# A graph block in three passes over a 4096 x 4096 matrix: when row sums are taken, when a block's accumulator is read, and when the experts' weights are loaded

**Trace summary.** How to read it: one execution, slowest core, us unless ns; L and a number is a source line. 1 busy time by engine, 2 the same in 40 slices (tenths; PEclk the granted TensorE clock), 3 DMA queues, 4 the chain that set the end, 5 groups by cost and what they waited for, 6 DMA issues and landing times.

```text
span 1124.8 us, 18850 instructions
## 1 busy us (share of the span) xinstructions
PE 1043.1 (93%) x5566; PEld 564.5 (50%) x5566; DVE 635.7 (57%) x1509; ACT 518.5 (46%) x786; POOL 238.8 (21%) x360
## 2 busy tenths in 40 slices
PE   3799999999969999999999999879999999999977
PEld 1244444444435555556565555535565555655534
DVE  5777878876356677776867676523332333323333
ACT  4654666665336465553636453314243342333423
POOL 0421222221111433424242422410100001010010
PEclk9988999999989999999999999989999999999989
DMA  9999999998797667494948556254736547374200
GB/s 373 417 417 387 377 395 389 391 392 349 293 414 264 224 226 294 154 351 144 367 154 328 212 218 207 75 170 156 245 118 228 163 163 243 119 234 147 86 9 10
DMA packets 75698, 278.46 MB, mean 248 GB/s; under 512 B 8464, under 2 KB 8464, under 8 KB 75280
## 3 DMA queue, kind: packets, MB, share of 16 engines
q1 hardware_dynamic: 74304, 270.57, 65.3%
q10 hardware_dynamic: 720, 5.38, 1.2%
q0 software_dynamic: 640, 2.10, 0.5%
HBM read 208.80 MB, written 69.21 MB: 247 GB/s over the span
## 4 chain that ended last, share of the span: by engine, by line
PE 72%; DMA 10%; issue 6%; ACT 6%; DVE 2%; SPq 1%; POOL 1%; ACTq 0%; DVEq 0%; POOLq 0%
PE b_ps L382 34%; PE acc_ps L382 34%; DMA ring<-adj_dram 9%; DMA saved_halves<-halves 1%; PE tr_ps L382 1%; PE b_ps L582 1%; ACT L900 1%; PE tr_ps L405 1%; ACT wide L910 1%; ACT halves L311 1%; ACT wide L900 1%; DVE union L319 1%; ACT wide L970 0%; ACT L913 0%; ACT union L311 0%
## 5 line engine op out<-in xcount | busy, mean ns | idle before, releaser
L382 PE MATMUL acc_ps<-ring,feat 128*128 128x512 f16 x768 | 184.7, 383 | 6.7 <-DVE feat L1188 5.9
L319 DVE TENSOR_TENSOR halves<-ring,halves 128x1024 f16<-128x1024 f32 x128 | 154.0, 1232 | 55.9 <-ACT halves L311 55.6
L311 ACT ACTIVATE halves<-ring 128x1024 f16<-128x1024 f32 x128 | 130.8, 1049 | 69.4 <-DMA ring<-adj_dram 40.0
L1356 DVE SCALAR_TENSOR_TENSOR x<-b_ps,gate,x 128x128 f32 (+1 forms) x256 | 72.1, 344 | 157.3 <-PE b_ps L382 157.3
L382 PEld LDWEIGHTS acc_ps<-ring,feat 128*128 128x128 f16 x768 | 75.5, 100 | 94.0 <-issue 20.0
L382 PE MATMUL acc_ps<-halves,feat 128*128 128x512 f16 x384 | 93.5, 395 | 24.5 <-DVE halves L319 16.4
L319 DVE TENSOR_TENSOR union<-ring,union 128x1024 f16<-128x1024 f32 x64 | 87.3, 1381 | 31.3 <-ACT union L311 31.2
L382 PE MATMUL b_ps<-wide,par 128*128 128x512 f32 x192 | 101.2, 609 | 4.1 <-ACT wide L970 2.0
L382 PE MATMUL acc_ps<-halves,sup 128*128 128x512 f16 x384 | 94.1, 393 | 4.1 <-ACT z_t L801 2.7
L382 PEld LDWEIGHTS b_ps<-par,wide 128*128 128x128 f32 x640 | 79.9, 191 | 35.0 <-issue 18.9
L382 PE MATMUL b_ps<-par,wide 128*128 128x128 f32 x640 | 88.2, 281 | 2.7 <-DVE x L1356 1.8
(11 more groups left out here) (188 smaller groups left out, 1523.0 us busy)
## 6 DMA issues: line engine op xcount, KB each, us to landing
ring<-adj_dram SPq DMA_DIRECT2D x192, 512.0 KB, 6.9
ring<-saved_halves SPq DMA_DIRECT2D x192, 512.0 KB, 4.7
saved_halves<-halves SPq DMA_DIRECT2D x88, 512.0 KB, 7.0
saved_halves<-union SPq DMA_DIRECT2D x40, 512.0 KB, 6.4
side<-x_dram SPq DMA_DIRECT2D x4, 512.0 KB, 6.4
out_dram<-x POOLq DMA_DIRECT2D x8, 256.0 KB, 3.7
x<-x_dram ACTq DMA_DIRECT2D x1, 1792.0 KB, 15.5
par<-par_dram ACTq DMA_DIRECT2D x1, 1666.5 KB, 10.3
```

Of the source, the lines that this page charges most:

```text
L311: nc.scalar.activation(buffer(ph, q)[:, 0], ring[:, q % SLOTS], ACT.Copy).then_inc(hi_done, 1)
L319: dve.tensor_tensor(buffer(ph, q)[:, 1], ring[:, q % SLOTS], buffer(ph, q)[:, 0], ALU.subtract).then_inc(lo_done, 1)
L382: return nc.tensor.matmul(o, l, r, start=start, stop=stop, **k)
L1356: V.scalar_tensor_tensor(out=x[:, t0 + c, :], in0=b7[:, c * D:(c + 1) * D], scalar=gate[:, c, e:e + 1], in1=x[:, t0 + c, :], op0=ALU.mult, ...
```

**Old kernel.**

| what | value |
| --- | --- |
| time, median of 3 runs | 1125.97 us (1121.14 to 1126.53) |
| the profiled execution: time, span | 1126.41 us, 1124.8 us |
| busy over the span: PE, DVE, ACT, POOL | 1043.1, 635.7, 518.5, 238.8 us |
| chain of waits, share of span: PE, DMA, issue, ACT | 72%, 10%, 6%, 6% |
| 62.5 to 92.5 us (pass 0): PE busy, granted clock | 30.00 of 30 us, 1.00 |
| 92.5 to 125 us (pass 0; TensorE idle 2.50 us early in it): PE busy, granted clock | 30.00 of 32.5 us, 0.89 |
| 150 to 250 us (pass 0): PE busy, granted clock | 100.00 of 100 us, 1.00 |
| 290 to 340 us (pass 0 to pass 1): PE busy, granted clock, DMA share | 39.17 of 50 us, 0.90, 1.01 |

**Reference program.**

```python
# 1: graph step with degrees
adj1 = adj + eye(4096);  dis = adj1.sum(axis=1) ** -0.5
x = x + (dis[:, None] * adj1 * dis[None, :]) @ (ln(x) @ W.T + b)
# 2: Mamba-2 block: in-projection, 4-tap convolution, SiLU, scan over chunks of 128, gated norm, out-projection
x = x + mamba2(ln(x))
# 3: two graph convolutions over the same adj, one on ln(x), one on a given x2; each: relu MLP of 3 layers
x = x + concat(mlp1((2 + eps1) * (adj @ ln(x))), mlp2((2 + eps2) * (adj @ x2))) @ Wm.T + bm
# 4: 8 dense experts of 3 layers, weighted by a softmax router
x = x + moe(ln(x))
```

**Change tried.** In pass 0 the ones products come after every second pair of strips, for four strips at once, and `split_used` is counted up by 4 there (before: after each pair, by 2). The load of the experts' weights (0.5 MB for the first layer, 1 MB for the others) moves from block 1 of pass 0 to the end of pass 1, and so does the split of the first weights into halves on VectorE. Between pass 0 and pass 1's second block, ScalarE reads the accumulator before it splits the first four strips, not after, and TensorE turns the normalized block after two strips, not five. In every block of pass 1 strip 11 moves from behind the first chunk's scores to ahead of them, and strip 12 from behind the second chunk's to behind the first's.

```diff
--- before.py
+++ after.py
@@ -187,7 +187,7 @@
         saved_halves = nc.dram_tensor("saved_halves", (NB, G, P, GJ, BT), F32, kind="Internal").ap()
 
         x2_stage = side[:].rearrange("p (e j s) d -> p e j s d", e=2, j=GJ)
-        ew1_stage = side[:, NT - E:, :]
+        ew1_stage = sup[:, NT - E:, :]
         ew1_16 = pc("ew1").bitcast(F16).rearrange("p (e k d) -> p e k d", e=E, k=2)
         fresh = sb("fresh", [P, C, D])
 
@@ -422,14 +422,17 @@
                         ins = mm(acc_ps[:], feat16[:, i, 1, :], hi_lo[:, 0, j, :], start=False, stop=i == NT - 1)
                     if q == G - 1:
                         ins.then_inc(p0["acc"], 1)
+
+            def row_sums(b, q0):
+
                 if q0 == 0:
                     wait(pe, p0["colsum"], b)
-                for q in (q0, q0 + 1):
+                for q in range(q0, q0 + 4):
                     hi_lo = buffer(0, q)
                     for g in range(2 * GJ):
                         ins = mm(b7[32 * g:32 * (g + 1), :], ones16[:], hi_lo[:, g % 2, g // 2, :],
                                  start=q == 0, stop=q == G - 1, tile_position=(0, 32 * g))
-                ins.then_inc(split_used, 2)
+                ins.then_inc(split_used, 4)
 
             def degrees(a):
 
@@ -472,6 +475,8 @@
                 first = isinstance(b, int) and b == 0
                 for k in range(G // 2):
                     strips0(b, 2 * k)
+                    if k % 2:
+                        row_sums(b, 2 * k - 2)
                     if k == 0:
                         if before:
                             degrees(b - 1)
@@ -608,13 +613,14 @@
                     wait(pe, p1["yT"], C * a)
                     for c in range(C):
                         nc.tensor.transpose(b7[:, c * P:(c + 1) * P], z_t[:, c * P:(c + 1) * P], ident).then_inc(p1["zt_ps"], 1)
-                fill(0, 5)
+                norm_fill = 2 if isinstance(b, int) and b == 1 else 5
+                fill(0, norm_fill)
                 if before:
                     wait(pe, p1["x2"], C * a)
                     for c in range(C):
                         wait(pe, ln_norm, 4 * (NB + a) + c + 1)
                         nc.tensor.transpose(tr_ps[:, c * P:(c + 1) * P], xhat[:, c, :], ident).then_inc(p1["xt_ps"], 1)
-                fill(5, 6)
+                fill(norm_fill, 6)
                 if before:
                     wait(pe, p1["xt_sb"], b)
                     wait(pe, p1["ee"], C * a)
@@ -646,15 +652,13 @@
                     acum = cols[:, 0, :, :].rearrange("p c h -> p (c h)")
                     mm(b5[:, 2 * CH:3 * CH], pc("last"), acum).then_inc(p1["end_ps"], 1)
                     nc.tensor.transpose(b5[0:CH, P:2 * P], acum, ident).then_inc(p1["rowT_ps"], 1)
-                fill(9, 11)
+                fill(9, 12)
                 if before:
                     chunk_scores(a, 0)
-                fill(11, 12)
+                fill(12, 13)
                 if before:
                     chunk_scores(a, 1)
                     chunk_outputs(a, 0)
-                fill(12, 13)
-                if before:
                     chunk_scores(a, 2)
                     chunk_outputs(a, 1)
                     chunk_turn(a, 0)
@@ -828,9 +832,6 @@
             make_hi(act, 0, 0, 8, G)
             make_hi(act, 0, 1, 0, LEAD0)
 
-            act.wait_ge(x2_lo, 8)
-            act.dma_start(ew1_stage, par_in[:, ew:ew + E * D].rearrange("p (e d) -> p e d", e=E)).then_inc(experts_loaded, 16)
-            act.dma_start(par[:, ew + E * D:], par_in[:, ew + E * D:]).then_inc(experts_loaded, 16)
 
             def iter0(b):
 
@@ -859,7 +860,6 @@
             make_hi(act, 1, 0, 8, 12)
             layer(NB - 1, 2)
             make_hi(act, 1, 0, 12, G)
-            make_hi(act, 1, 1, 0, AHEAD)
 
             def next_halves(a):
 
@@ -873,16 +873,25 @@
                     make_hi(act, *here, lo, hi)
 
                 wait_block_used(act, 1, a)
+                if isinstance(b, int) and b == NB:
+                    act.dma_start(ew1_stage, par_in[:, ew:ew + E * D].rearrange("p (e d) -> p e d", e=E)).then_inc(experts_loaded, 16)
+                    act.dma_start(par[:, ew + E * D:], par_in[:, ew + E * D:]).then_inc(experts_loaded, 16)
                 wait(act, p1["zt_ps"], 4 * a)
                 if isinstance(b, int) and b == 1:
                     wait(act, p0["mlp_ps"], 3 * NB)
                 A(z_t[:], acc_ps[:], ACT.Copy).then_inc(p1["z_sb"], 1)
-                hi(4, 8)
+                first = isinstance(b, int) and b == 1
+                if first:
+                    hi(0, AHEAD)
+                else:
+                    hi(AHEAD, 8)
                 wait(act, p1["xt_ps"], 4 * b)
                 wait(act, p1["zp_ps"], 2 * a)
                 if isinstance(b, int) and b == 1:
                     wait(act, p0["sup_ps"], NB)
                 A(xhat_t[:], tr_ps[:], ACT.Copy).then_inc(p1["xt_sb"], 1)
+                if first:
+                    hi(AHEAD, 8)
                 for m, (k, bk) in enumerate(((2, b4), (0, b2), (1, b3))):
                     wait(act, p1["proj_ps"], 3 * a + m + 1)
                     wait(act, p1["carry"], a + 1)
@@ -1156,10 +1165,6 @@
             merged(0)
             make_lo(dve, 0, 2, LEAD0 - 2, LEAD0)
             prepare()
-            dve.wait_ge(experts_loaded, 32)
-            V.tensor_copy(ew1_16[:, :, 0], ew1_stage).then_inc(ew1_split, 1)
-            dve.wait_ge(ew1_split, 1)
-            V.tensor_tensor(ew1_16[:, :, 1], ew1_stage, ew1_16[:, :, 0], ALU.subtract).then_inc(ew1_split, 1)
             with dve.Fori(2, NB - 1) as b:
                 iter0(b, True)
                 make_lo(dve, 0, b + 1, 0, LEAD0 - 2)
@@ -1177,7 +1182,6 @@
             make_lo(dve, 1, 0, 14, G)
             dve.wait_ge(prep_pe, 2)
             V.tensor_copy(head[:].rearrange("p k n -> p (k n)"), b6[:, 0:2 * CH]).then_inc(prep_dve, 1)
-            make_lo(dve, 1, 1, 0, AHEAD)
 
             V.memset(xbc[:, :, 0:TAPS - 1], 0.0).then_inc(p1["carry"], 1)
 
@@ -1206,9 +1210,13 @@
                 wait(dve, p1["x1"], 4 * a + 4)
                 n = NB + a
                 norm_stats(n, lambda c: x[:, t0 + c, :])
-                lo(4, 7)
+                first = isinstance(b, int) and b == 1
+                if first:
+                    lo(0, 2)
+                else:
+                    lo(AHEAD, 7)
                 norm_apply(n, lambda c: x[:, t0 + c, :], lambda c: xhat[:, c, :])
-                lo(7, 8)
+                lo(2 if first else 7, 8)
                 wait(dve, p1["dtraw_ps"], b)
                 V.tensor_tensor(dts[:, 0], b5[:, 0:CH], head[:, 0], ALU.add).then_inc(p1["dtv"], 1)
                 wait(dve, p1["dtv"], b)
@@ -1261,6 +1269,11 @@
                 lo(8, G)
                 if late:
                     next_apply1(a - 1)
+                if isinstance(b, int) and b == NB:
+                    dve.wait_ge(experts_loaded, 32)
+                    V.tensor_copy(ew1_16[:, :, 0], ew1_stage).then_inc(ew1_split, 1)
+                    dve.wait_ge(ew1_split, 1)
+                    V.tensor_tensor(ew1_16[:, :, 1], ew1_stage, ew1_16[:, :, 0], ALU.subtract).then_inc(ew1_split, 1)
 
                 def heads(ap, n):
                     return ap.unsqueeze(2).broadcast_to([ap.shape[0], NH, n])
```

**Predicted.** TensorE, gap-free from about 96 us to pass 0's end, bounds it, with ScalarE's order deciding; 11 + 2 + 9 - 5 - 2 - 4 - 2 + 1 = +10 us, lowered to +7: 1133 us, range 1119 to 1145.

**After the run.** New time over old: 1.0043, so close to no change.

The changed kernel takes 1131.8 us (median; 1128.54 to 1133.68), the kernel before 1126.26 us in the same comparison: ratio 1.0043, 95% interval 1.003 to 1.0056. It is slower, by 5.5 us.

The account below looks back on a forecast made before the run.

Parts of the forecast that it names:

- the step from +10 down to +7 us: Whole kernel: the summed +10 us was lowered to +7 us because half of it rested on the clock.
- gaps between blocks of the first pass: Pass 0 block boundaries: two splits and the accumulator's read hold TensorE 2.2 us at each of five, 11 us.
- wait at the end of the first pass: End of pass 0: four splits instead of two go ahead of the accumulator's read, 2 us more.
- granted clock after the gaps: Pass 0: TensorE's clock falls after half the boundary gaps, 3.6 us lost as after the 2.50 us idle, 9 us.
- fewer groups of ones products: Pass 0: half as many groups of ones products saves 0.7 us in each of seven blocks, 5 us.
- experts' weights later: Pass 0, near 94 us: without the weights' split the stall shrinks by about 2 us.
- early read in the second pass: Start of pass 1's second block: reading ahead of the splits cuts the 7.65 us idle by about 4 us.
- strip 11 ahead of the scores: Pass 1 blocks: strip 11 waits instead of the scores (0.60 + 0.90 us), saving 0.3 us a block, 2 us.
- late loads at the end of the second pass: End of pass 1: the late weights cost about 1 us.

**Why the forecast was right, and where its terms were not.**

The forecast was about 7 us slower (1133 us), and 1131.8 us was measured, 5.5 us slower than the kernel before. The mechanism was right; that the total came so near is in part luck: the terms below add up to +3.2 us where the forecast's sum was +10, the step from +10 down to +7 us was a cautious guess, and about 2 us came from outside its terms.

**The main cause.** Counting used strips by four in the first pass cost about 17 us, and everything else in the change gave about 12 us back. With the ones products and the count after each pair of strips again and all else kept, the kernel took 1114.5 us; with the count by four alone added to the kernel before, it took 1143.9 us, 18 us more than without. What makes the count dear is the program order of ScalarE and not the longer hold of the buffers: with the four-strip groups kept, and only four instead of six strips of the next block split ahead of the accumulator's read, the kernel took 1108.2 us, the fastest of all, and the six gaps of 2.10 to 2.18 us between blocks were gone. The forecast named this step: two splits of 2.00 us together and the read of 0.69 us would stand between a complete accumulator and the next block.

The terms of the sum, forecast beside what the traces show:

| term | forecast | shown |
| --- | --- | --- |
| gaps between blocks of the first pass | +11 (five of 2.2) | +13.0 (six of 2.10 to 2.18) |
| wait at the end of the first pass | +2 | +1.9 (4.62 against 2.73) |
| granted clock after the gaps | +9 | +8.4 (five falls, 1.6 to 1.7 each) |
| fewer groups of ones products | -5 | -7.6 (seven blocks of 1.08: 33.22 us with a gap of 2.18, against 32.12) |
| experts' weights later | -2 | -6.9 (with the count by two kept) |
| early read in the second pass | -4 | -0.2 |
| strip 11 ahead of the scores | -2 | about -4.6 |
| late loads at the end of the second pass | +1 | +0.9 (wait of 1.14 against 0.24) |
| last block of the second pass after that | none | -1.7 |

The shown terms add up to +3.2 us. In addition the first block of the second pass took 3.1 us longer (30.06 against 26.96 us), of which 1.7 us is one of the five clock falls above and most of the rest longer waits for split strips (0.60 and 2.02 us against 1.28), and the third pass 0.2 us longer: +4.8 us, beside 5.4 us between the two spans. The last 0.6 us is not accounted for. The terms depend on the order in which the parts are added; here the weights come first, then the count by four.

**The gaps: right.** In the changed kernel TensorE waited for the read of the accumulator eight times in the first pass, 24.3 us in all, against two times and 10.8 us. The forecast counted five gaps and met six; the sixth stands where the kernel before waited for VectorE, busy with the weights' split among other things.

**The clock: right in size.** Gaps of the same length did not always lower it: after four of the six, 12 products took 4.34 to 4.45 us instead of 2.75, and after the other two 2.76. One gap of 2.1 us thus costs TensorE between 2.1 and 3.9 us. In a second trace of the same first pass (taken with a change in the second pass alone) the clock fell after three of the six gaps, and not after the same ones; what decides it is not shown. The guess that half of the gaps would be followed by a fall, at 3.6 us each, came out close by luck, since more falls (five) were cheaper (1.7 us).

**The experts' weights: 6.9 us with the count by two kept, instead of 2.** With the weights late and the count by two, the second pass began at 284.92 us instead of 291.84, and in the first pass those two programs differ only in the weights. 5.5 of the 6.9 us lie in the block that held the stall: 37.88 us between two reads of the accumulator in the kernel before, 32.36 with the late weights. The forecast saw the stall of 2.50 us near 94 us go, and forgot that the lowered clock behind it goes as well. It had charged the new gaps with a fall of the clock, but had not credited the old stall with its own. The other 1.4 us lie in the block before, where the first strip pair took 5.30 us in one trace and 4.25 in the other, ahead of any work on the weights on VectorE; no run shows that the weights caused that. In the changed kernel less of the gain is left, since the sixth gap (2.17 us) and its clock fall (1.70 us) stand at the same boundary: 6.9 less 3.9 is 3.0 us, near the forecast of 2. With the count by four in both, the second pass began at 301.75 us with the early weights, and at 299.66 and 300.63 us in two traces with the late ones.

**The early read: 0.2 us instead of 4.** The idle time of 7.65 us before the transposes shrank to 0.94 us, as foreseen, but the read was not the last thing in the way. Once it was early, the first strip's low half was late, behind four updates of `x` and the statistics on VectorE: TensorE idled 4.26 us and ran the next 12 products at a lowered clock (5.28 us instead of 2.75), and then idled 1.02 us more ahead of the block's first scores: with the 0.94 us, 8.8 us lost. With the late read put back it idled 7.67 us once, and the next 24 products took 6.62 us instead of 5.34: 9.0 us lost. From the last product of the second pass's first block (with `head_in`) to the first product with the second block's accumulator (with `z_t`) it took 59.55 us with the early read and 59.78 us with the late one, and the kernels took 1131.8 and 1132.6 us, which can't be told apart.

**Strip 11: the wait only changed places, and the gain came from the clock in two blocks.** As forecast, the 1.5 us of waiting at the scores became 1.45 us of waiting for the strip's low half. The forecast's 0.3 us a block did not come: from one block's first product with `z_t` to the next's, the kernel before took 50.14, 50.14, 50.05 and 49.95 us in four of six blocks and the changed kernel 50.04, 50.02, 50.04, 50.04 and 49.96 in the first five. But the two other blocks of the kernel before took 51.77 and 51.73 us. In these two the granted clock was low for a while (0.97 from 400 to 450 and from 500 to 550 us, 1.00 in the other four windows up to 700 us), and the strip behind the scores took 2.74 and 2.69 us instead of 1.47; in the changed kernel the clock is 1.00 in all six windows. The kernel before with the count by four alone has the old order too: two of its six blocks took 51.64 and 51.58 us, with 0.97 in those windows (600 to 700 us), and the other four 50.14 or 50.15. The three other kernels with the new order show 1.00 in all windows and no block above 50.73 us. The changed kernel's sixth block took 50.72 us: the late loads stand ahead of its last read and add 0.9 us. The 4.6 us of the table are the 3.0 us that the six blocks together gained, these 0.9 us, and 0.6 us in the block before them (60.35 against 59.78 us, with the old and the new order in two kernels that both have the late read). So a gain came, but mostly by another way than forecast. Its size is luck: no run shows in how many blocks the clock would fall in another execution, and no run changed the order of the strips alone.

**The groups of ones products.** A block without gaps and without a clock fall took 32.13 us with eight groups and 30.87 us with four (with four strips split ahead of the read), about 0.3 us for each group less. The forecast had 0.7 us a block, from half of the groups' visible time. By the starts of the rows 16 ones products at once take 0.98 us and twice eight 1.10, which is 0.5 us a block. The rest is in the neighbours: 12 strip products take 2.68 us from their start to the next where ones products follow and 2.59 where none do, and the eight small products behind them 0.91 us after ones products and 0.81 without. The rows do not show this as idle time. The Trainium skill, page "TensorEngine Tiling (Array Packing)", section "Key Properties", says that changing the tiling mode drains TensorE. The 0.3 us per group agree with it, as far as fewer changes between products of 128 and of 32 columns are what was saved; no run separates this from other reasons.

**What to carry to other kernels.**

Where a count releases a buffer, making it coarser moves the release later, and an engine that works in program order then stands still in front of it, with everything that follows on that engine: look what stands behind the first instruction that the later release holds, and put the urgent read ahead of it. Before crediting or charging a gap on TensorE, look at the products behind it too: here the lowered clock cost nearly as much again as the gap (1.7 us on 2.2), and the removal of a stall of 2.50 us shortened its block by 5.5 us. When one wait is taken away, search the next input that the same instruction stream needs, and when it is ready.

**What the runs showed of the hardware.**

Gaps of almost the same length (2.10 to 2.18 us) between equal work were followed by a fall of the granted clock four times of six, and three times of six, after other gaps, in a second trace of the same first pass. The length of the gap alone thus does not decide it; what does is not shown. In the kernel before, two short waits of 0.59 and 0.90 us in each block of the second pass were followed by a fall in some blocks (6 products in 2.74 us instead of 1.47 at 404 us, granted clock 0.97 from 400 to 450 and from 500 to 550 us) and not in others (1.47 us at 455 us), while one wait of 1.45 us in the changed kernel's blocks was not: 1.00 in all windows of 50 us from 400 to 700 us.
